# Row loads one slot earlier, dot products at the slot's end, scores in FFN blocks four and five, and each rounding behind its GELU

**Profiler page.** The page is one execution under the profiler, slowest core; times in us unless marked ns, Lnnn a source line. Parts: engine busy times, 40 slices in busy tenths (PEclk is TensorE's granted clock), DMA queues, the critical chain, the costliest instruction groups (busy, mean ns, idle before and its releaser), DMA issues.

```text
span 1684.9 us, 34698 instructions
## 1 busy us (share of the span) xinstructions
PE 1557.9 (92%) x10560; PEld 1411.2 (84%) x10560; DVE 1383.2 (82%) x3550; ACT 1210.2 (72%) x2095; POOL 1148.5 (68%) x1553
## 2 busy tenths in 40 slices
PE   3999999999999899999999999989999999999995
PEld 2888888888888888888888888878888888888885
DVE  6688878888888788887887888788888888888874
ACT  5677777777777677667777677667777777777753
POOL 3367767775676666665666566676777787877786
PEclk9899999999999999999999999999999999999998
DMA  6422242223221321122112211221122211221121
GB/s 209 157 88 76 76 137 89 76 85 129 89 76 60 107 86 51 51 69 83 51 52 80 72 51 51 97 80 64 51 82 81 90 64 65 87 101 63 64 64 51
DMA packets 72940, 137.13 MB, mean 81 GB/s; under 512 B 7216, under 2 KB 44976, under 8 KB 72752
## 3 DMA queue, kind: packets, MB, share of 16 engines
q1 hardware_dynamic: 72752, 134.90, 23.7%
HBM read 101.33 MB, written 33.55 MB: 80 GB/s over the span
## 4 chain that ended last, share of the span: by engine, by line
DVE 36%; PE 30%; issue 24%; POOL 4%; ACT 3%; DMA 1%; DVEq 1%; POOLq 0%; ACTq 0%; SPq 0%
PE ps_hid L771 10%; PE ps_acc L838 10%; DVE hid_lo L997 6%; PE ps_turn L785 5%; DVE dot_junk L900 5%; DVE h L981 4%; DVE dot_junk L903 3%; DVE score L916 3%; PE ps_turn L850 3%; DVE stats L958 3%; DVE mv L962 2%; POOL rstd L456 2%; ACT hid_hi L682 2%; DVE h L975 2%; DVE ps_acc L975 2%
## 5 line engine op out<-in xcount | busy, mean ns | idle before, releaser
L838 PE MATMUL ps_acc<-w_hi,hid_hi 128*128 128x256 f32 x1536 | 449.2, 292 | 66.4 <-DVE h L981 56.9
L838 PE MATMUL ps_acc<-w_hi,hid_lo 128*128 128x256 f32 x1536 | 434.3, 283 | 0.0
L838 PE MATMUL ps_acc<-w_lo,hid_hi 128*128 128x256 f32 x1536 | 434.3, 283 | 0.0
L675 ACT ACTIVATE hid<-ps_hid,b_col 128x512 f32<-128x512 f32 x384 | 263.1, 685 | 166.6 <-PE ps_hid L771 164.8
L838 PEld LDWEIGHTS ps_acc<-w_hi,hid_hi 128*128 128x128 f32 x1536 | 291.3, 190 | 81.2 <-DVE h L981 66.6
L771 PE MATMUL ps_hid<-ht_hi,w_hi 128*128 128x512 f32 x768 | 315.8, 411 | 0.0
L454 POOL TENSOR_TENSOR var<-mv,eps_t 128x2 f32<-128x2 f32 x224 | 70.1, 313 | 358.2 <-DVE mv L962 358.0
L771 PE MATMUL ps_hid<-ht_hi,w_lo 128*128 128x512 f32 x768 | 305.1, 397 | 0.0
L771 PE MATMUL ps_hid<-ht_lo,w_hi 128*128 128x512 f32 x768 | 304.6, 397 | 0.0
L997 DVE TENSOR_TENSOR hid_lo<-hid,hid_hi 128x512 fp32r<-128x512 f32 x288 | 263.3, 915 | 48.4 <-ACT hid_hi L682 48.1
L838 PEld LDWEIGHTS ps_acc<-w_lo,hid_hi 128*128 128x128 f32 x1536 | 292.1, 190 | 0.0
(11 more groups left out here) (75 smaller groups left out, 3497.3 us busy)
## 6 DMA issues: line engine op xcount, KB each, us to landing
adj_t<-in_adj SPq DMA_DIRECT2D x16, 1024.0 KB, 6.9
x_mid<-x_new SPq DMA_DIRECT2D x32, 512.0 KB, 3.0
no_edge<-masks SPq DMA_DIRECT2D x32, 512.0 KB, 4.7
x_t<-x_mid SPq DMA_DIRECT2D x32, 512.0 KB, 4.2
x_res<-x_mid SPq DMA_DIRECT2D x32, 512.0 KB, 5.2
x_t<-in_x SPq DMA_DIRECT2D x16, 512.0 KB, 6.3
masks<-no_edge SPq DMA_DIRECT2D x16, 512.0 KB, 3.0
x_res<-in_x SPq DMA_DIRECT2D x16, 512.0 KB, 7.3
```

The costliest lines, as they stand in the source:

```text
L675: nc.scalar.activation(hid[:, k % G_RING, :], ps_hid[k % F1_BANKS][:, :], ACT.Gelu, bias=b1_col[:, u.layer, k:k + 1]).then_inc(hid_set, st ...
L838: mm = nc.tensor.matmul(ps_acc[pair][:, half * D:(half + 1) * D], g[:, k, cols], w[:, k, :], start=(n == 0), stop=(n == len(terms) - 1))
```

**Old kernel.**

| What | Value |
|---|---|
| time, median of three (lowest to highest) | 1688.54 us (1687.94 to 1688.58) |
| the profiled execution's own time, and its span | 1686.65 us, 1684.9 us |
| PE busy | 1557.9 us, 92% |
| PEld busy | 1411.2 us, 84% |
| DVE busy | 1383.2 us, 82% |
| ACT busy | 1210.2 us, 72% |
| POOL busy | 1148.5 us, 68% |
| chain that ended last | DVE 36%, PE 30%, issue 24%, POOL 4%, ACT 3% |
| mean granted TensorE clock | 0.989 of full speed |

**Task.**

```python
mask = adj + eye(512) > 0
x0 = x
for l in range(3):
    si, sj = x @ attn_w[l, :256], x @ attn_w[l, 256:]
    scores = leaky_relu(si[:, :, None] + sj[:, None, :] + attn_b[l], 0.2)
    attn = softmax(where(mask, scores, -inf))
    h = layernorm(x + attn @ x, g1[l], beta1[l])
    ff = gelu(h @ W1[l] + b1[l]) @ W2[l] + b2[l]
    x = layernorm(h + ff, g2[l], beta2[l])
return plain_layernorm(x0 + x)
```

**Patch.** The row tile `x_t` gets two buffers, and its load is issued a slot earlier (for a unit `n` three ahead of `u`). Three of the four dots of a unit move to the end of the slot before, the fourth stays behind FFN block one; the spread of `s_j` on TensorE moves from block six to block three, and the scores go in two pairs behind blocks three and four (the fourth and the fifth), with the shifts right behind. ScalarE rounds an FFN block directly behind its GELU instead of behind the next GELU, and does the leaky step ahead of the split of `x`. The exponentials are written over the scores, so the tile `prob` is gone, and the scores of the next unit wait for the transposes. The mask of a unit is loaded a slot earlier too, behind the residual's load. GpSimd scales the first pair of rows of the second norm earlier.

```diff
-        x_t = sb("x_t", [P, NT, D])
+        x_t = sb("x_t", [P, 2, NT, D])
-        prob = sb("prob", [P, NT, N])
...
+            def load_rows(u):
+                source, layer_before = source_of_x(u)
+                if u.has_before(2):
+                    sp.wait_ge(dotted, u.at - UNIT)
+                    sp.wait_ge(x_lo_set, u.at - UNIT)
+                load_x(x_t[:, u.parity], source, layer_before, x_in[u.parity])
...
-                if w and not w.is_first():
-                    load_prepare(w)
+                if n and not n.is_first():
+                    load_rows(n)
                 if v:
                     load_residual(v)
...
                     store_mask(w)
+                if n and not n.is_first():
+                    load_mask(n)
...  (GpSimd)
                     add_b2(u)
+                if prev:
+                    scale_rows(prev, 0)
...
                     hidden_lo(u, 1)
                 if prev:
-                    scale_rows(prev, 0)
+                    shift_rows(prev, 0)
                 if v:
                     rstd_of(v.at, 1, moments1, mv1, var1, rstd1, rstd1_set, 4)
-                if prev:
-                    shift_rows(prev, 0)
...  (ScalarE)
-                    act.wait_ge(turned, u.at)
...
-                    if u and k > 0:
-                        hidden_hi(u, k - 1)
+                    if u:
+                        hidden_hi(u, k)
...
-                if u:
-                    hidden_hi(u, FT - 1)
...
                 if w:
+                    leaky(w)
                     split_x(w)
-                    leaky(w)
...  (TensorE)
-                    if w and k == 6:
+                    if w and k == 3:
                         spread_sj(w)
...  (VectorE)
-                        dve.wait_ge(prob_set, u.at)
+                        dve.wait_ge(turned, u.at)
...
-                    if w and k in (1, 2):
-                        dots(w, 2 * k - 2)
-                        dots(w, 2 * k - 1)
+                    if w and k == 1:
+                        dots(w, NT - 1)
...
-                    if w and FT - NT <= k < FT - 1:
-                        scores(w, k - (FT - NT))
+                    if w and k == 3:
+                        scores(w, 0)
+                        scores(w, 1)
+                    if w and k == 4:
+                        scores(w, 2)
+                        scores(w, 3)
+                        shifts(w)
                 if v:
                     residual1(v, 1)
                     moments(v.at, 1, y1_set, y1_row, stats1, mv1, moments1)
-                if w:
-                    scores(w, NT - 1)
-                    shifts(w)
...
                     h_lo(v, 0)
                     h_lo(v, 1)
+                if n:
+                    for t in range(NT - 1):
+                        dots(n, t)
```

More of the change, by code:

```diff
@@ L59, in has_before, with loads_of_parity @@
         return self.at >= n * UNIT
+    def loads_of_parity(self):
+        return self.at // (2 * UNIT) + 1
     def first_of_layer(self):
@@ L185, in gnn_program @@
         adj_in = sem("adj_in")
-        x_in = sem("x_in")
+        x_in = [sem("x_in_even"), sem("x_in_odd")]
         x_res_in = sem("x_res_in")
@@ L275, in unit @@
                 return Unit(i // B, i % B * UNIT, i % 2, B) if 0 <= i < L * B else None
-            for i in range(-2, L * B + 2):
-                slot(unit(i - 2), unit(i - 1), unit(i), unit(i + 1), unit(i + 2))
+            for i in range(-3, L * B + 2):
+                slot(unit(i - 2), unit(i - 1), unit(i), unit(i + 1), unit(i + 2), unit(i + 3))
         block = ctx.enter_context(nc.Block())
@@ L307, in load_x, with load_mask @@
                     sp.wait_ge(stored, layer_before)
-                    sp.dma_start(tile[:, :, :].rearrange("p t d -> p (t d)"), source).then_inc(signal, 16)
+                    sp.dma_start(tile.rearrange("p t d -> p (t d)"), source).then_inc(signal, 16)
                 else:
-                    sp.dma_start(tile[:, :, :], source).then_inc(signal, 16)
-            def load_prepare(u):
+                    sp.dma_start(tile, source).then_inc(signal, 16)
+            def load_rows(u):
                 source, layer_before = source_of_x(u)
+                if u.has_before(2):
+                    sp.wait_ge(dotted, u.at - UNIT)
+                    sp.wait_ge(x_lo_set, u.at - UNIT)
+                load_x(x_t[:, u.parity], source, layer_before, x_in[u.parity])
+            def load_mask(u):
                 at = u.at
@@ L316, in load_prepare @@
                     adj_source = node_rows(adj_rows, u.graph16 * (N // UNIT))
-                    if u.is_first():
-                        load_x(x_t, source, layer_before, x_in)
                     if u.has_before():
@@ L330, in load_prepare @@
                         .then_inc(masked, 16)
[L331 to L335, removed]
             def store_mask(u):
@@ L350, in load_residual @@
                     sp.wait_ge(y1_set, at)
-                load_x(x_res, source, layer_before, x_res_in)
+                load_x(x_res[:, :, :], source, layer_before, x_res_in)
             def load_first(u):
@@ L394, in _ @@
             sp.dma_start(attn_b_bc[:, :], attn_b.partition_broadcast(P)).then_inc(attn_in[0], 16)
-            load_prepare(Unit(0, 0, 0, B))
+            load_rows(Unit(0, 0, 0, B))
+            load_mask(Unit(0, 0, 0, B))
             load_weights(0)
@@ L399, in _, with slot @@
                 sp.dma_start(b1_col[:, :, :], b1.rearrange("l (k p) -> p l k", p=P)).then_inc(b1_in, 16)
-            def slot(old, prev, u, v, w):
+            def slot(old, prev, u, v, w, n):
                 if v and v.first_of_layer() and v.layer > 0:
                     load_weights(2 * v.layer + 1)
-                if w and not w.is_first():
-                    load_prepare(w)
+                if n and not n.is_first():
+                    load_rows(n)
                 if v:
@@ L447, in split_x @@
                 pool.wait_ge(x_hi_set, u.at + UNIT)
-                tt(x_lo[:, :, :], x_t[:, :, :], x_hi[:, :, :], ALU.subtract).then_inc(x_lo_set, UNIT)
+                tt(x_lo[:, :, :], x_t[:, u.parity], x_hi[:, :, :], ALU.subtract).then_inc(x_lo_set, UNIT)
             def rstd_of(u_at, pair, moments, mv, var, rstd, signal, of):
@@ L637, in exps @@
                     act.wait_ge(leaked, u.at + steps(t + 1, NT))
-                    nc.scalar.activation(prob[:, t, :], score[:, t, :], ACT.Exp, bias=shift[:, t:t + 1],
+                    nc.scalar.activation(score[:, t, :], score[:, t, :], ACT.Exp, bias=shift[:, t:t + 1],
                                          accum_out=denom[:, t:t + 1]).then_inc(prob_set, steps(1, NT))
             def split_x(u):
-                act.wait_ge(x_in, u.at + UNIT)
+                act.wait_ge(x_in[u.parity], u.loads_of_parity() * UNIT)
                 if u.has_before():
                     act.wait_ge(agg_done, u.at)
-                nc.scalar.activation(x_hi[:, :, :], x_t[:, :, :], ACT.Copy).then_inc(x_hi_set, UNIT)
+                nc.scalar.activation(x_hi[:, :, :], x_t[:, u.parity], ACT.Copy).then_inc(x_hi_set, UNIT)
             def prob_hi(u, jt):
@@ L785, in turn_prob @@
                     mm = nc.tensor.transpose(ps_turn[jt % 2][:, it * P:(it + 1) * P],
-                                             prob[:, it, jt * P:(jt + 1) * P], ident[:, :])
+                                             score[:, it, jt * P:(jt + 1) * P], ident[:, :])
                 mm.then_inc(turned, steps(1, NT))
@@ L893, in dots @@
                         dve.wait_ge(attn_in[u.layer], 16 if u.layer else 32)
-                    dve.wait_ge(x_in, u.at + UNIT)
+                    dve.wait_ge(x_in[u.parity], u.loads_of_parity() * UNIT)
                     if u.has_before():
@@ L899, in dots @@
                     dve.wait_ge(dotted, u.at + steps(2 * t - 2, 2 * NT))
-                v_.tensor_tensor_reduce(dot_junk[:, 2 * t % 4, :], x_t[:, t, :], attn_w_bc[:, u.layer, 0, :],
+                v_.tensor_tensor_reduce(dot_junk[:, 2 * t % 4, :], x_t[:, u.parity, t, :], attn_w_bc[:, u.layer, 0, :],
                                         1.0, attn_b_bc[:, u.layer:u.layer + 1], ALU.mult, ALU.add,
                                         s_i[:, t:t + 1]).then_inc(dotted, steps(1, 2 * NT))
-                v_.tensor_tensor_reduce(dot_junk[:, (2 * t + 1) % 4, :], x_t[:, t, :], attn_w_bc[:, u.layer, 1, :],
+                v_.tensor_tensor_reduce(dot_junk[:, (2 * t + 1) % 4, :], x_t[:, u.parity, t, :], attn_w_bc[:, u.layer, 1, :],
                                         1.0, 0.0, ALU.mult, ALU.add,
@@ L1052, in slot @@
                     third_norm(prev, 1)
-                if not u and not w:
+                if not u and not w and not n:
                     return
```

**Outcome.** About level: a run takes 0.39% more time than it did.

| What | Before | After |
|---|---|---|
| median (lowest to highest), six runs each | 1688.24 us (1685.76 to 1688.63) | 1694.83 us (1691.55 to 1697.38) |
| ratio after to before, 95% interval | | 1.0039 (1.0026 to 1.0052) |
| span of the profiled execution | 1684.9 us | 1689.7 us |

The change made the kernel 0.4% slower: a small loss that a gain and a loss leave over. The table gives the length of a slot, taken from the trace as the median distance from one `x_lo` subtraction on GpSimd to the next, over some ten slots in each layer.

The account below looks back on a forecast made before the run. TensorE was taken as the fullest engine, stopped by VectorE's late h. Removing 57 us of stops and some 12 us at the transposes, less about 18 us given back, made -51 us: 1637 us, 1614 to 1666 in 8 of 10 cases.

Parts of the forecast that it names:

- h should come more than 1.2 us sooner, and the stop should vanish: First half of h on VectorE: three tiles, about 3.4 us, leave the stretch before it, so TensorE no longer stops.
- The stop in front of the third row tile: TensorE in the second FFN product waits for the first half of h: 46 stops, 56.9 us, all to be removed.
- 4.6 us to four tiles: The dots ahead of the residual hold VectorE from 834.94 to 839.51; moving three tiles was to free about 3.4 us.
- The loss at the transposes of h: TensorE waits 18.1 us there, mostly one long wait taken for the run's edge; some 12 us counted as removed.
- Dots at the slot's end: Six moved dots take 2.9 us against VectorE's 2.2 us wait; pt_lo 0.3 to 0.7 us later, 14 to 32 us back.
- The gain: TensorE's stops of 57 us and some 12 us at the transposes removed, about 18 us given back: -51 us.
- The forecast way to the slower side: Moved dots stretch beside GpSimd's work, pt_lo 2 us late in 46 slots: 92 against 69 us, 1712 us; slower 0.08.

**Why the prediction was wrong.**

- **The main cause: GpSimd's order, which the prediction left out of the sum.** The change scales and shifts the first pair of rows of the second norm earlier on GpSimd. In the first two layers this brings the 2.55 us subtraction that makes `x_lo` onto the last two tiles of `h` on VectorE, which then took 3.0 us where they take 0.87 us alone. TensorE stood for them ahead of the transposes of `h` in 28 slots of these layers, 38.0 us in all, 1.23 us in the slot followed here. With the subtraction held back until `h` was written, and nothing else altered, the kernel took 1646.9 us in place of 1694.8 us; with GpSimd's old order put back it took 1650.6 us; GpSimd's new order alone, put into the kernel before, took 1727.9 us against 1686.6 us.
- **The contention, as the traces show it.** While GpSimd's subtraction ran, VectorE's operations with two SBUF inputs all but stood still: the pair of `h` (3.00 us), and, in the third layer of the changed kernel with GpSimd's old order, a dot (2.54 us against 0.47 us). Those with a PSUM input kept their time: a pair of `ht_lo` subtractions, which read a PSUM tile, took 1.29 us wholly inside the `x_lo` subtraction (third layer of the kernel after) and 1.29 us with GpSimd idle (second layer). The Trainium skill, "SBUF — State Buffer", section "Who interferes with whom", says that a VectorE instruction with two SBUF inputs contends with a GpSimd instruction that reads SBUF, and that the order of issue decides which one blocks; these traces agree in the one order that they show at length, for `h` began 0.25 us after the subtraction and ended 0.7 us behind it.
- **"h should come more than 1.2 us sooner, and the stop should vanish" failed, again by GpSimd's order.** The stop in front of the third row tile fell only from 56.9 to 28.2 us. Counted from the start of a slot's transposes (825.80 before, 801.03 after) the first half of `h` was written at 26.3 us before and 25.8 us after: 0.5 us sooner. With GpSimd's old order put back (transposes from 826.37) it was written at 24.7 us, 1.6 us sooner than before, and the stop came to 0.9 us in the whole run. GpSimd's new order had stretched the way there: the low part of the fifth FFN block took 1.25 us beside GpSimd's scaling and 0.69 us without it, and the first of the shifts' operations, beside a GpSimd subtraction that stands behind the scaling, 0.84 and 0.38 us. VectorE had two new waits as well, 1.57 us for the rounding of block four and 1.32 us for `rstd`; they stayed (1.57 and 1.30 us) when the stop went, so they are not what kept it.
- **The dots were read too evenly.** The prediction gave 4.6 us to four tiles and took 3.4 us for the three that leave. In the trace of the kernel before, the first three tiles took 2.3 us together (834.94 to 837.20) and the fourth took 2.3 us alone, beside GpSimd's own low part of an FFN block and its `h_b` sums. VectorE was being stretched by GpSimd before the change, and a row of the prediction shows it: the low part of an FFN block right behind the dots took 1.22 us, where the same operation takes 0.69 us elsewhere in that slot.
- **The loss at the transposes of h was taken as removable.** The prediction removed 12 of the 18.1 us there, though it took most of them for the run's edge. They rose to 54.2 us: all of `h` was written 29.5 us after the slot's start before and 30.2 us after, 0.5 us gained and then 1.16 us lost in the stretched pair. With GpSimd's old order put back they were still 17.2 us, 9.0 us of it in one wait, so that term was not there to gain.
- **What was right, and what was luck.** Dots at the slot's end were to delay `pt_lo` by 0.3 to 0.7 us in every slot and give 14 to 32 us back. TensorE's wait there rose by 18.4 - 2.9 = 15.5 us, but that it falls into the range is luck: 15.2 us of the 18.4 stand in the third layer, in 13 stops, where the subtraction runs later and meets the first of the dots (1.18 us in the kernel after); in the slot of the second layer VectorE was through with the dots and still waited 0.24 us for the rounded transpose. The gain was right in kind: with GpSimd's old order put back the stop in front of the third row tile did vanish and slots of the first two layers fell from 33.35 us to 32.08 and 31.83 us; the third layer, whose third sum keeps the subtraction off `h`, got 0.85 us a slot faster with the whole change. With the subtraction held back the kernel came to 1646.9 us, 40 us faster than the 1686.6 us of the kernel before, where 51 us were forecast.
- **The forecast way to the slower side named another overlap.** It let the moved dots meet GpSimd's work in all slots. In the slot of the second layer the dots ran at 0.42 to 0.48 us each, free of it; it was `h` that met the subtraction.

**What to carry to other kernels.**

Where VectorE and GpSimd both read SBUF, an instruction moved on GpSimd is a change to VectorE: lay the two timelines side by side, and look at which two-input VectorE operation the long GpSimd one now falls on, above all when TensorE waits for that operation. In a profile the loss does not show as a wait but as a longer VectorE operation of the same shape (0.87 us against 3.00 us), so compare durations by shape, in the kernel before too. And a part of a change that looks like mere order needs a term in the sum: with GpSimd's old order the rest of the change took 36 us off the kernel, and the new order cost some 44 us.

**What the runs showed of the hardware.**

Beside one and the same GpSimd subtraction, VectorE operations that read a PSUM tile kept their time (1.29 us for two of 128x512) and a dot with two SBUF inputs did not (1.18 us, elsewhere 0.47). VectorE in the third layer of the kernel after:

```profile
1311.80 1.29 DVE L990 TENSOR_TENSOR ht_lo<-ps_turn,ht_hi 128x512 fp32r<-128x512 f32 x2 [1.53 <-ACT ht_hi L662]
1313.01 1.18 DVE L902 CUSTOM_DVE_ANT_0 dot_junk<-x_t,attn_w_bc,attn_b_bc 128x256 bf16<-128x256 f32 x1
```

GpSimd there:

```profile
1311.51 2.40 POOL L453 TENSOR_TENSOR x_lo<-x_t,x_hi 128x1024 fp32r<-128x1024 f32 x1
```

After a stop the clock can fall. In the third layer of the changed kernel with GpSimd's old order, TensorE stood for 2.48 us up to 1404.66, and the granted clock then fell to about half, the lower of its two levels (1.2 GHz), and was back at the upper one (2.4 GHz) from 1410. Busy time of that kernel by stretches of 2 us (PE, PEld, DVE, ACT, POOL, then the granted clock, DMA share and GB/s):

```profile
1402.00:1404.00 2.00, 0.18 (x1) 0.00 (x0) 1.98 (x11) 0.69 (x1) 0.00 (x0) 1.00 0.89 311
...
1406.00:1408.00 2.00, 2.00 (x6) 1.57 (x5) 1.98 (x7) 1.12 (x3) 0.88 (x2) 0.51 0.00 0
...
1410.00:1412.00 2.00, 2.00 (x17) 1.87 (x16) 1.98 (x9) 1.53 (x3) 1.35 (x3) 1.00 0.01 4
```

At the lower level a matmul of 128x512 took 0.63 us where 0.40 us is usual here. Eleven slots of that layer have a stop of about 2.5 us at this place. In six of them the mean granted clock was 0.95 and the slot lasted 35.9 to 36.3 us; in the other five it was 1.00 and the slot lasted 34.8 us, once 35.6 us. So a fall of the clock goes with some 1.2 us more, and what decides whether it follows such a stop is open.
